# Attention in a vision tower: scores of two pairs placed among the values' matmuls, first layer's head mixing placed in the pair loop

**Profile.** One profiled execution on the slowest core, in us unless ns is written; L12 is line 12 of the kernel. 1 busy time (PEld: TensorE's weight loads), 2 busy tenths in 40 slices (PEclk: granted clock), 3 DMA queues, 4 the chain that ended last, 5 costly groups with the idle time before them and its releaser, 6 DMA issues. The chain is left out here.

```text
span 1495.9 us, 51179 instructions
## 1 busy us (share of the span) xinstructions
PE 1346.9 (90%) x20731; PEld 847.3 (57%) x20731; DVE 871.6 (58%) x2980; ACT 860.2 (58%) x1489; POOL 607.4 (41%) x311
## 2 busy tenths in 40 slices
PE   2899989989999999999998999999976486999995
PEld 1686755545555555555555555555655365667664
DVE  6554755565556555555555565555427655776764
ACT  4444445667777767776777676777614133453632
POOL 3000014667666656765666666766640000000000
PEclk9999999999999999999999999999987579799997
DMA  4757443444444434443444344444323010111100
GB/s 113 223 144 170 126 118 78 103 104 111 115 112 108 117 95 113 106 113 96 115 112 111 96 112 114 109 115 112 74 68 99 1 33 2 33 37 58 32 1 17
DMA packets 63402, 138.94 MB, mean 93 GB/s; under 512 B 13643, under 2 KB 20834, under 8 KB 63156
## 3 DMA queue, kind: packets, MB, share of 16 engines
q1 hardware_dynamic: 62068, 132.55, 34.2%
q10 hardware_dynamic: 1120, 3.29, 0.7%
HBM read 74.85 MB, written 10.48 MB: 57 GB/s over the span
## 5 line engine op out<-in xcount | busy, mean ns | idle before, releaser
L429 PE MATMUL bank<-imgs,r_h 64*64 64x450 f16 (+2 forms) x7056 | 407.9, 373 | 13.5 <-issue 10.9
L596 ACT ACTIVATE g<-bank,gn 128x256 f32<-128x256 f32 x392 | 198.8, 567 | 223.5 <-DVE gn L822 223.5
L886 POOL TENSOR_TENSOR vv<-vv,expo 128x8 f32<-128x8 f32 x101 | 165.4, 1637 | 395.6 <-DVE vv L809 393.9
L429 PEld LDWEIGHTS bank<-imgs,r_h 64*64 64x64 f16 x7056 | 192.3, 107 | 183.6 <-issue 59.7
L606 ACT ACTIVATE g2r<-bank,gn 128x256 f32<-128x256 f32 x392 | 250.4, 813 | 22.2 <-DMA g2s<-g2r 14.8
L892 POOL TENSOR_TENSOR imgs<-g,imgs 128x1024 f16<-128x1024 f32 x98 | 209.3, 2136 | 83.7 <-DVE gn L822 83.7
L898 POOL TENSOR_TENSOR mid<-g2s,mid 128x1024 f16<-128x1024 f32 x98 | 209.9, 2142 | 6.4 <-ACT mid L621 4.9
L782 DVE BATCH_NORM_STATS2 stat<-bank 128x6 f32<-128x256 f32 x392 | 139.6, 420 | 113.3 <-PE bank L429 113.2
L429 PE MATMUL bank<-imgs,r_l 64*64 64x480 f16 (+2 forms) x3528 | 202.3, 371 | 0.0
L449 PE MATMUL bank<-big,mid 128*64 128x384 f16 x1536 | 197.7, 326 | 4.8 <-ACT g2r L606 4.7
L453 PE MATMUL bank<-big,mid 128*64 128x192 f16 x1536 | 189.0, 246 | 0.0
(11 more groups left out here) (186 smaller groups left out, 1683.7 us busy)
## 6 DMA issues: line engine op xcount, KB each, us to landing
g2s<-g2r SPq DMA_DIRECT2D x392, 128.0 KB, 2.4
im<-x_dram SPq DMA_DIRECT2D x294, 134.7 KB
g<-in_proj SPq DMA_DIRECT2D x48, 256.0 KB, 4.2
w<-in_w SPq DMA_DIRECT2D x16, 576.0 KB, 5.0
z_dram<-g2s SPq DMA_DIRECT2D x96, 54.0 KB
mid<-z_dram SPq DMA_DIRECT2D x6, 864.0 KB, 10.6
x_dram<-big ACTq DMA_DIRECT2D x2, 1488.4 KB, 10.6
big<-in_x SPq DMA_DIRECT2D x3, 784.0 KB, 7.6
```

The costliest lines, as they stand in the source:

```text
L429: mm = pe.matmul(o[:, :, lo:hi, xl:xh], w[CH * r:CH * r + CH, t, :], img(s, part)[CH * r:CH * r + CH, 2 * h:2 * h + 2, lo + dy - 1:hi + dy ...
L596: op = act.activation(g1[s][:, k, :], c1p[s][k // 2][:, (k % 2) * PIX:(k % 2) * PIX + PIX], ACT.Gelu, bias=gn[s][:, 1, 0, k:k + 1], scale= ...
L886: pool.tensor_tensor(vv[:, 2], vv[:, 1], expo[:, 0:2 * QN].rearrange("p (l n) -> p l n", l=2), ALU.pow)\
```

**Timings so far.**

| what | before |
|---|---|
| median of 3 runs | 1497.54 us (1493.3 to 1499.04) |
| the profiled execution's own time | 1497.72 us |
| its span in the trace | 1495.9 us |
| TensorE matmul busy | 1346.9 us (90%) |
| VectorE busy | 871.6 us (58%) |
| ScalarE busy | 860.2 us (58%) |
| GpSimd busy | 607.4 us (41%) |
| mean granted TensorE clock | 0.951 |

**Task.**

```python
# h: (16, 49, 192) from the tokenizer
def _L0_attn_ref(x, Wq, bq, Wk, bk, Wv, bv, Wo, bo):
    ...
    q = jnp.einsum('bsd,hde->bhse', x, Wq) + bq[None, :, None, :]
    k = jnp.einsum('bsd,hde->bhse', x, Wk) + bk[None, :, None, :]
    v = jnp.einsum('bsd,hde->bhse', x, Wv) + bv[None, :, None, :]
    scale = np.float32(1.0 / np.sqrt(DH))
    scores = jnp.einsum('bhqe,bhke->bhqk', q, k) * scale
    probs = jax.nn.softmax(scores, axis=2)     # over the queries
    ctx = jnp.einsum('bhqk,bhke->bhqe', probs, v)
    ctx = ctx.transpose(0, 2, 1, 3).reshape(x.shape[0], x.shape[1], H * DH)
    return ctx @ Wo + bo
...
    # second layer, in _L0_ffn_ref
    attn = jax.nn.softmax(jnp.einsum('bhqd,bhkd->bhqk', q, k) * scale, axis=-1)
    o = jnp.einsum('bhqk,bhkd->bqhd', attn, v).reshape(Bx, Nx, C)
    x = x + (o @ proj_w.T + proj_b)
...
h = _layernorm(h + _L0_attn_ref(...), axis=-1)
h = _layernorm(h + _L0_ffn_ref(...), axis=-1)
```

**Modification.** The scores of pairs 0 and 1 are issued ahead of the values of pairs 0 and 4, and VectorE takes their maximum and subtraction (`front`) ahead of adding the bias to the values of pairs 0 and 4 (`v_bias`). TensorE's wait for all six query/key copies moves ahead of the values. In layer 0 the output projection of a group (`joined`) is issued in the pair loop, in banks 6 and 7, and VectorE's addition of it (`add`) too; groups 4 and 5 come in the two closing turns of TensorE's loop and group 6 after it. In layer 1 it stays behind the loop, waits for the context copies group by group, and takes turns on four banks instead of two. All thirteen `h_tok` transfers are issued by SyncE.

```diff
--- before.py
+++ after.py
@@ -1009,7 +1009,7 @@
                 for dst, src in ATTN[L]:
                     sp.dma_start(dst, src).then_inc(t_attn[L], 16)
                 if L == 0:
-                    for dst, src in PIECES[0::2]:
+                    for dst, src in PIECES:
                         sp.dma_start(dst, src).then_inc(t_in, 16)
                     for dst, src in CONST:
                         sp.dma_start(dst, src).then_inc(t_const, 16)
@@ -1098,6 +1098,17 @@
                                        start=True, stop=True)
                 mm.then_inc(t_ctx, 1)
 
+            def joined(L, g, bank):
+
+                k = L * NG + g
+                pe.wait_ge(t_ctxc, L * NPAIR + g + 2)
+                if g >= (4 if L else 2):
+                    pe.wait_ge(t_oc, k - 3 if L else k - 1)
+                for c in range(NCH):
+                    mm = pe.matmul(bank[0:GT, 0:E], ctx_T[:, c, g * GT:g * GT + GT], wo[L][:, c, :],
+                                   start=(c == 0), stop=(c == NCH - 1))
+                mm.then_inc(t_o, 1)
+
             def attention(L):
                 pe.wait_ge(t_attn[L], 16 * len(ATTN[L]))
                 pe.wait_ge(t_trc, (L + 1) * NG)
@@ -1111,10 +1122,12 @@
                                            x_T2[:, c, h * HT:h * HT + HT], start=(c == 0), stop=(c == 1))
                         mm.then_inc(t_qk, 1)
                         n += 1
-                pe.wait_ge(t_qkc, L * 6 + 4)
+                pe.wait_ge(t_qkc, L * 6 + 6)
                 if L == 0:
                     pe.wait_ge(t_z, 1)
                 for n in range(NPAIR):
+                    if n in (0, NPAIR // 2):
+                        scores(L, n // 4)
                     if n >= 2:
                         pe.wait_ge(t_vc, L * NPAIR + n - 1)
                     for r in range(2):
@@ -1124,28 +1137,22 @@
                             mm = pe.matmul(o, x_T[:, c * TOK + t0:c * TOK + t0 + 64], wv[L][:, c, :],
                                            start=(c == 0), stop=(c == 1))
                     mm.then_inc(t_v, 1)
-                pe.wait_ge(t_qkc, L * 6 + 6)
-                pe.wait_ge(t_vc, (L + 1) * NPAIR)
-                for n in range(NPAIR + 2 + L):
+                for n in range(2, NPAIR + 2 + L):
                     if n < NPAIR:
                         scores(L, n)
+                    if n == 2:
+                        pe.wait_ge(t_vc, (L + 1) * NPAIR)
                     if L == 0:
-                        if n >= 2:
-                            context0(n - 2)
+                        context0(n - 2)
+                        if n >= 4:
+                            joined(L, n - 4, PS[6 + n % 2])
                     else:
                         if 2 <= n < NPAIR + 2:
                             turn(n - 2)
                         if n >= 3:
                             context1(n - 3)
-                pe.wait_ge(t_ctxc, (L + 1) * NPAIR)
-                for g in range(NG):
-                    k = L * NG + g
-                    if k >= 2:
-                        pe.wait_ge(t_oc, k - 1)
-                    for c in range(NCH):
-                        mm = pe.matmul(PS[g % 2][0:GT, 0:E], ctx_T[:, c, g * GT:g * GT + GT], wo[L][:, c, :],
-                                       start=(c == 0), stop=(c == NCH - 1))
-                    mm.then_inc(t_o, 1)
+                for g in range(NG) if L else range(NG - 1, NG):
+                    joined(L, g, PS[g % 4] if L else PS[6 + g % 2])
 
             transpose_tokens(0, res)
             attention(0)
@@ -1217,8 +1224,6 @@
 
         @block.scalar
         def _(act):
-            for dst, src in PIECES[1::2]:
-                act.dma_start(dst, src).then_inc(t_in, 16)
             act.sem_inc(e_hg, 4)
 
             def tokens_out(n):
@@ -1356,7 +1361,7 @@
                 link(dve.tensor_tensor(h_tok[:, :, :], h_tok[:, :, :], rows[0:GT, 2 + L:3 + L, :].to_broadcast([GT, NG, E]),
                                        ALU.add))
                 dve.wait_ge(t_vz, 2)
-                for n in range(NPAIR):
+                def v_bias(n):
                     dve.wait_ge(t_v, L * NPAIR + n + 1)
                     if L == 0:
                         dve.tensor_tensor(v1[:, n, :, 0:DH], PS[6 + n % 2][:, 0:E].rearrange("p (h d) -> p h d", d=DH),
@@ -1383,7 +1388,8 @@
                         dve.tensor_tensor(p[:, :, :], p[:, :, :], ri[:, :].unsqueeze(2).to_broadcast([128, HEADS, SEQ]),
                                           ALU.mult).then_inc(t_p, 1)
 
-                for n in range(NPAIR):
+                def front(n):
+
                     k = L * NPAIR + n
                     dve.wait_ge(t_sc, k + 1)
                     p = prob[k % 3]
@@ -1401,12 +1407,25 @@
                         ins = dve.tensor_tensor(p[:, h, :], PS[j][:, 0:NJ[j] * SEQ].rearrange("p (c t) -> p c t", t=SEQ),
                                                 mx[:, h].unsqueeze(2).to_broadcast([128, NJ[j], SEQ]), ALU.subtract)
                     ins.then_inc(t_sub, 1)
-                    if n:
-                        finish(n - 1)
+
+                def add(g):
+                    bank = PS[g % 4] if L else PS[6 + g % 2]
+                    dve.wait_ge(t_o, L * NG + g + 1)
+                    dve.tensor_tensor(h_tok[:, g, :], h_tok[:, g, :], bank[0:GT, 0:E], ALU.add).then_inc(t_oc, 1)
+
+                for n in range(NPAIR):
+                    if n % 4 == 0:
+                        front(n // 4)
+                    v_bias(n)
+                finish(0)
+                for n in range(2, NPAIR):
+                    front(n)
+                    finish(n - 1)
+                    if L == 0 and n >= 5:
+                        add(n - 5)
                 finish(NPAIR - 1)
-                for g in range(NG):
-                    dve.wait_ge(t_o, L * NG + g + 1)
-                    dve.tensor_tensor(h_tok[:, g, :], h_tok[:, g, :], PS[g % 2][0:GT, 0:E], ALU.add).then_inc(t_oc, 1)
+                for g in range(0 if L else NPAIR - 5, NG):
+                    add(g)
                 dve.wait_ge(t_oc, (L + 1) * NG)
 
             def prepare(i, s, piece):
```

**Estimate beforehand.** Attention was taken as a chain of dependent steps: value matmuls, pairs paced by VectorE, then the projection alone on TensorE. Gains 4 + 0.7 + 0.5 + 2.8 + 1.5 + 0.4, about 10 us, gave 1488 us, range 1481 to 1495.

**After the run.** The edit saved 0.71% of the run time.

The changed kernel takes 1485.76 us (median of 7 runs, 1481.34 to 1491.2) against 1497.27 us before (7 runs, 1491.06 to 1499.04). The ratio is 0.9929, 95% interval 0.9902 to 0.9955. The profiled execution took 1485.76 us, its span is 1483.7 us, its mean granted clock 0.961 (0.951 before).

A forecast was written before the change was run, and what follows sets the result against it.

The forecast's parts named there:

- The largest term of the sum: End of layer 0: projection groups move into the pair loop; some 6 us go, 2 us charged, net 4 us gained.
- The tail: End of layer 0: only groups 5 and 6 stay behind the last context, 1.9 us each at half clock, 3.8 us.
- The front of layer 0: Two score stages leave the chain, but TensorE waits for the last key copies and for banks: 0.7 us gained.
- the way to a slower kernel: Wait before first scores drops the clock, both layers' values at half rate: costs 16 us, about 1504 us; slower chance 0.04.
- The front of layer 1: Values hide both subtractions; 6.7 us behind them shrinks to two scores, a 1.9 us wait and an addition: 2.8 us gained.
- The clock in the pair loop of layer 1: Clock was 0.52 of full after the idle stretch; holding it high longer is worth 0 to 4 us, say 1.5.
- a shorter idle stretch after the values: Layer 1: the reason given why the clock may stay high longer, worth 0 to 4 us, say 1.5.
- The start: Before the first query/key matmul: output weights, on which it waits, may land earlier by 0.5 us.
- The later constants: Layer 0: six transfers put on SyncE delay the constants by some 3.5 us, which the longer front still hides.
- The second layer's projection: End of layer 1: the output projection gains 0.4 us by its earlier start.

**Why the prediction was right, and which terms were not.**

The forecast was 1488 us (1481 to 1495) from a sum of about 10 us gained; measured were 1485.76 us against 1497.27. The largest term of the sum holds, and so does the direction. That the total came so near is in part luck: the sum was all inside attention, where the two pairs of traces gained only 5.6 and 8.4 us, and terms that the sum had too high were made up by some that it did not have.

**The main cause is the first layer's projection in the pair loop.** The change puts the multiplication of the joined heads by `wo`, which stood behind the loop over the pairs, into that loop group by group. From VectorE's first softmax sum of layer 0 to the layer norm the kernel took 35.01 and 34.98 us in two traces before, 29.84 and 29.85 us in two traces after: 5.2 us. With the projection moved alone (and layer 1's projection starting group by group on four banks), that stretch took 30.29 us and the whole kernel 1491.58 us against 1497.42 (ratio 0.9955, interval 0.9933 to 0.9977); with the scores moved alone the stretch stayed at 35.10 us and the kernel took 1494.01 us (ratio 0.9975, interval 0.9944 to 1.0006). The forecast for it was 4 us: 6 saved behind the last context and 2 paid in the loop. In the traces, the part from the last scaling of layer 0 to the layer norm went from 11.40 us (1164.20 to 1175.60) to 4.58 us (1162.63 to 1167.21), a saving of 6.8 us, and the loop before it grew by 1.6 us. The tail was mis-sized because the forecast put each of the last two groups at 1.9 us, as at half clock; they took 2.15 us together at full clock, after a group that had taken 2.19 us alone at 0.50.

**The front of layer 0, from its last query/key matmul to its first sum, was forecast to gain 0.7 us; it lost 2.7 us in one trace and gained 0.3 us in the other** (14.69 and 11.66 us, against 11.76 and 12.13 before, mean 11.95). The step that failed is the assumption that the values would run at the same clock as before. The scores stand behind a 1.9 us wait for ScalarE's last key copies; during the values behind it the clock fell to 0.50 in three of the four traces that have this order in layer 0, and stayed at 1.00 in one. The forecast named this fall only as the way to a slower kernel.

**The front of layer 1, forecast at 2.8 us gained, lost 0.7 us** (17.12 to 17.84 us, and 17.13 to 17.79 in the second pair of traces). The step that failed is the same: the forecast charged the wait of 1.9 us but took the values at full clock. The first 32 value matmuls took 8.04 us, against 5.40 us for the last 32 at full clock. With the scores moved alone the clock stayed at 1.00 there, and the stretch took 14.92 us, a gain of 2.2 us. With the first scores placed after the values of two pairs, so that TensorE had matmuls while the keys were copied, the same stretch took 12.92 us and the kernel 1477.22 us. So the front can be hidden, and this order gave it away: the wait cost 1.9 us and the half clock 2.6. That the wait brings the half clock is suggested by this trace, not proved.

**The clock in the pair loop of layer 1, forecast at 1.5 us, was worth 3.0 us**: from the first sum to the last context matmuls the loop took 33.93 us before, at a mean granted clock of 0.79, and 30.95 us after, at 1.00, each within 0.02 us in the second traces. The direction was right, the reason too narrow. The loop also took only 31.25 us with the projection moved alone, where the scores and subtractions of layer 1 are in their old place. So a shorter idle stretch after the values is not needed for it; something earlier decides which stretch is spent at half clock.

**Two terms were missing.** The query/key matmuls of layer 1 took 1.0 to 1.2 us more (10.06 us before, 11.03 to 11.30) in every kernel that has the projection in the loop, since more of them run before the clock is up: its mean over them was 0.81 before and 0.73 after. The experts took 2.2 us less (230.5 to 228.3 us, in both pairs of traces), because one fall of the clock near their end is absent in the changed kernel. Two windows of the kernel before and the one of the changed kernel that answers to the second:

```profile
1465.40:1469.40 4.00, 3.20 (x19) 2.65 (x20) 1.58 (x4) 0.09 (x1) 0.00 (x0) 0.77 0.00 0
1469.40:1473.40 4.00, 4.00 (x28) 3.32 (x27) 1.60 (x4) 0.00 (x0) 0.00 (x0) 0.80 0.02 4
...
1459.40:1463.40 4.00, 4.00 (x35) 3.46 (x34) 2.51 (x6) 0.00 (x0) 0.00 (x0) 1.00 0.02 4
```

TensorE had waited 3.4 us for VectorE just ahead of this place in all eight traces. The clock fell there in four of them: both of the kernel before, the one with the projection moved alone (230.9 us of experts) and the one with the first scores two pairs later (230.4 us). It stayed at 1.00 in the four that have the first scores ahead of all values (228.2 and 228.3 us).

**The start was forecast at 0.5 us and gave 1.6 and 0.9 us in the two pairs of traces**: from the first transfer to the first query/key matmul 6.37 and 6.34 us before, 4.74 and 5.49 after, and 6.32 us when the six of the 13 `h_tok` transfers that the change gave to SyncE were put back on ScalarE. The other traces narrow the gap: 5.95 us with all transfers on SyncE and the first scores two pairs later, 6.14 us with six on ScalarE and one part of the change alone, where ScalarE's copies of the tokens ended last and not the weights. The Trainium skill, "DMA: Bandwidth & Descriptors", section "Issuing engines are not separate DMA queues", says that transfers started by different engines share the same 16 DMA engines and interleave. The traces agree in so far as the last weights, which the first query/key matmul waits for, land sooner when no transfer is started beside them. The later constants, forecast to be hidden, were not in the first trace: VectorE began its addition of the bias rows only at 1125.01 us and took up the first scores at 1126.60 instead of their end at 1125.41, and TensorE then waited 1.98 us for a bank, against 0.92 us in the second trace, where VectorE was ready in time. So by this difference they cost some 1.1 of the 3.0 us between the two traces; I put the rest down to the half clock. Early constants alone did not help: with the transfers back on ScalarE the front took 15.26 us, at half clock.

**The second layer's projection was forecast to gain 0.4 us by its earlier start, and gained 0.40**: from the start of the last context matmuls to the layer norm 10.23 us before and 9.83 us after. It no longer waits 0.59 us for the last context copy; from its own start to the layer norm it takes 9.18 us instead of 8.92, at a mean granted clock of 0.81 instead of 0.84.

In attention the gains add up to 5.6 us in the first pair of traces (153.17 to 147.57) and 8.4 us in the second (153.76 to 145.37), with 2.2 us in the experts. The rest of the measured 11.5 us lies in the tokenizer, which no edit touches and whose length moved by 8.3 us between two traces of the same kernel (1112.2 and 1103.9 us). The interval of the ratio allows 7 to 15 us (1497.27 times 0.0045 and 0.0098), so that part can be scatter of executions and can't be credited to the change.

The Trainium skill, "TensorE: Matmul & The Clock Gate", section "HAM oscillation — how this bites in real kernels", describes a kernel whose matmuls start at half clock each time after TensorE had waited for a transfer. The traces agree with it only in part. The slow values of layers 0 and 1 stand behind a wait of 1.9 us for ScalarE's copies, but they began at 1.00 in layer 0 of the first trace and fell later. The trace with only the scores moved had the same 1.9 us wait in layer 1 and kept 1.00 through the values, and the wait of 3.4 us in the experts was followed by a fall in four traces of eight. So one wait did not settle it here. Which history brings the fall was not isolated and stays open.

**What to carry to other kernels.**

A matmul stage that stands alone behind a vector-paced loop can be cut into groups and put into the loop's slack: here 9.5 us of work cost 1.6 us in the loop and left 2.2 us of matmuls behind it. When work is moved ahead to hide behind matmuls, see that the matmul engine doesn't first have to wait for that work's inputs; the values of two pairs ahead of it turned a loss of 0.7 us into a gain of 4.2 us at the front of layer 1, of which the clock took 1.6 us back in the pair loop and 2.1 us in the experts. Where the clock moves between two levels, compare two traces of each kernel stretch by stretch before crediting a difference to an edit.

**What was not expected of the hardware.**

- The clock's falls are partly repeated and partly not. In two traces of one kernel, layer 1 and the experts agreed to 0.1 us each, but the tokenizer ended at 1112.2 and 1103.9 us, with the same code ahead of it.
- An edit changes stretches that it doesn't touch: the pair loop of layer 1 by 2.7 us with the projection moved alone (33.93 to 31.25), and the experts, 200 us later, by 2.2 us between the kernel before and the changed one.
- The first 32 value matmuls of layer 1 and the last 32, equal in work, took 8.04 us and 5.40 us one after the other, at mean granted clocks of 0.66 and 1.00.
